# Gate row gb stored beside each token's row and applied in both expert stages; expert sums returned in eight parts

**Profiler page.** One profiled execution on the slowest core, in us unless ns is written; L12 is line 12 of the kernel. 1 busy time (PEld: TensorE's weight loads), 2 busy tenths in 40 slices (PEclk: granted clock), 3 DMA queues, 4 the chain that ended last, 5 costly groups with the idle time before them and its releaser, 6 DMA issues. The chain is left out here.

```text
span 1057.3 us, 15642 instructions
## 1 busy us (share of the span) xinstructions
PE 680.8 (64%) x4397; PEld 514.5 (49%) x4397; DVE 603.6 (57%) x2038; ACT 421.4 (40%) x951; POOL 529.7 (50%) x606
## 2 busy tenths in 40 slices
PE   3989999996213999999897028456654454444420
PEld 2456666665211898888897015334442343222310
DVE  1688777775787676666554665399987111111115
ACT  1767777772000655555464013233336332222200
POOL 3231565335301688888886460122210688888870
PEclk9999999998555999999999559787675555555555
DMA  5600333300001233333333600223310233333338
GB/s 146 214 1 2 93 92 94 93 11 11 21 0 18 33 43 42 43 44 44 44 42 37 159 1 1 61 65 88 92 55 1 55 51 52 53 50 52 52 34 238
DMA packets 102681, 61.47 MB, mean 58 GB/s; under 512 B 18976, under 2 KB 97872, under 8 KB 102608
## 3 DMA queue, kind: packets, MB, share of 16 engines
q0 software_dynamic: 24960, 20.24, 13.5%
q1 hardware_dynamic: 73488, 38.24, 13.4%
q10 hardware_dynamic: 4160, 2.10, 0.8%
HBM read 35.35 MB, written 25.20 MB: 57 GB/s over the span
## 5 line engine op out<-in xcount | busy, mean ns | idle before, releaser
L1356 POOL DMA_INDIRECT acc<-ysc,idx x72 | 115.9, 1610 | 31.2 <-issue 18.0
L1411 PE MATMUL ps<-w2s,hid_e 128*128 (+1 forms) x832 | 112.4, 278 | 0.4 <-ACT hid_e L1453 0.3
L1349 POOL DMA_INDIRECT gath<-hx,idx x72 | 73.5, 1021 | 77.2 <-DMA hx<-gateT 54.9
L2229 POOL DMA_INDIRECT acc<-ysc,idx x64 | 101.3, 1583 | 19.9 <-issue 19.2
L1411 PEld LDWEIGHTS ps<-w2s,hid_e 128*128 128x128 f32 x832 | 101.9, 193 | 3.5 <-issue 1.3
L2304 DVE TENSOR_SCALAR ysc<-ps,gath 128x128 f32<-128x128 f32 x64 | 18.0, 345 | 134.3 <-DMA acc<-ysc,idx 124.0
L665 DVE SCALAR_TENSOR_TENSOR qk<-ps,ex 128x1024 f32<-128x1024 f32 x64 | 78.2, 1222 | 25.3 <-ACT ex L582 25.2
L2221 POOL DMA_INDIRECT gath<-hx,idx x64 | 62.8, 982 | 57.3 <-SPq L2209 36.9
L870 PEld LDWEIGHTS ps<-qk 128*128 128x128 f32 x512 | 63.3, 194 | 54.3 <-issue 42.9
L580 ACT ACTIVATE ex<-ps 128x1024 f32<-128x1024 f32 x64 | 65.6, 1024 | 55.1 <-PE ps L861 54.6
L1393 PE MATMUL ps<-gT,w1t 128*128 128x128 f32 x576 | 82.4, 287 | 3.5 <-issue 1.8
(11 more groups left out here) (403 smaller groups left out, 1568.5 us busy)
## 6 DMA issues: line engine op xcount, KB each, us to landing
acc<-zt SPq DMA_DIRECT2D x4, 2112.0 KB, 9.9
accs<-acc SPq DMA_DIRECT2D x16, 512.0 KB, 7.2
hx<-rows SPq DMA_DIRECT2D x8, 384.0 KB, 2.7
gath<-hx,idx POOLq DMA_INDIRECT x136, 2.6
acc<-ysc,idx POOLq DMA_INDIRECT x136, 3.3
x_sb<-in_L_attn_x_dram ACTq DMA_DIRECT2D x4, 512.0 KB, 8.1
w1s<-in_L_ffn_W_dram SPq DMA_DIRECT2D x1, 2048.0 KB, 9.5
hx<-rows SPq DMA_DIRECT2D x8, 256.0 KB, 2.4
```

Of the source, the lines that this page charges most:

```text
L1349: eng.indirect_dma_start(out=gath[:, m % RING, :], out_offset=None, in_=hx0, in_offset=bass.IndirectOffsetOnAxis(ap=idx0[:, m:m + 1], axis ...
L1356: eng.indirect_dma_start(out=acc0[n % 2], out_offset=bass.IndirectOffsetOnAxis(ap=idx0[:, n:n + 1], axis=0), in_=ysc[:, n % 4, :], in_offs ...
L1411: last = eng.matmul(ps[:, 3 + q % 2, 0:D], hid[:, q % 2, k, :], w2, start=(k == 0), stop=(k == FK - 1))
L2229: eng.indirect_dma_start(out=acc[k % 2], out_offset=bass.IndirectOffsetOnAxis(ap=idx[:, e:e + 1], axis=0), in_=ysc[:, r % 2, k, :], in_off ...
```

**Starting point.**

| what | value |
|---|---|
| time, median of 3 runs | 1058.99 us (1057.83 to 1059.1) |
| the profiled execution's own time | 1059.09 us |
| span of the profiled execution | 1057.3 us |
| PE busy | 680.8 us (64%) |
| VectorE (DVE) busy | 603.6 us (57%) |
| GpSimd (POOL) busy | 529.7 us (50%) |
| ScalarE (ACT) busy | 421.4 us (40%) |
| last L0 addition issued; last of the moments done | 576.9 us; 612.1 us |
| last L1 addition issued; end of the span | 1026.6 us; 1057.3 us |

**Reference program.**

```python
# layer 0 (layer 1 is alike, with its own mixer and 64 experts)
h = _layernorm(x, axis=-1) * (1 + cb) + sb
x = x + gb * _L0_ffn_ref(h, ...)     # gb: one row of 128 per batch row

# L0 feed-forward: 8 experts, the 2*4096 best (expert, token) pairs are kept
out = einsum('es,esd->sd', gate, gelu(h @ W1[e] + b1[e]) @ W2[e] + b2[e]) + shared(h)
# L1 feed-forward: 64 experts, 8 for each token, at most 128 tokens an expert
out = segment_sum(ye[expert, pos] * weight, token) + shared(h)
```

**Patch.** The row `gb` of layer 0 and of layer 1 is written once behind each token's row in `hx0` and `hx` (four DMAs of 1 MB in the L0 attention stage). Each gathered row then brings it along: 1056 bytes for 544 in L0, 1280 for 768 in L1. The instruction that applied the gate value, a `tensor_scalar`, becomes a `scalar_tensor_tensor` that also multiplies by the gathered row. The multiplication by `grow` after the sums have come back is gone, and they come back in eight parts for four. The GpSimd queue waits for the zeroed arrays and the new rows before its first L0 gather, no longer behind the first four.

```diff
-        HW0, HXW = D + E0, D + E1
+        HW0, HXW = D + E0 + D, D + E1 + D
...
                     for i in range(NC):
                         eng.wait_ge(rows_ready, i + 1)
                         eng.dma_start(hx0_v[:, i * 4:i * 4 + 4, 0:D], rows[:, i % 2, :, :]).then_inc(hx0_stored[i % 2], 16)
+                        if 4 <= i < 6:
+                            rows_v, gated_rows = ((hx0_v, acc0_zeroed), (hx_v, acc_zeroed))[i - 4]
+                            eng.wait_ge(gates_ready, 1)
+                            for b in range(B):
+                                n = slice(b * NT // B, (b + 1) * NT // B)
+                                w = rows_v.shape[2] - D
+                                eng.dma_start(rows_v[:, n, w:w + D],
+                                              grow[:, (i - 4) * B + b, 1:2, :].to_broadcast([P, NT // B, D])
+                                              ).then_inc(gated_rows, 16)
...
+                        eng.wait_ge(acc0_zeroed, 96)
                         eng.wait_ge(hx0_gates, 16)
                         for m in range(LEAD):
                             gather(m)
-                        eng.wait_ge(acc0_zeroed, 48)
...
-                            eng.tensor_scalar(ysc[:, n % 4, :], yb[:, q % 2, :], gath[:, n % RING, ds(D + e, 1)], None,
-                                              ALU.mult).then_inc(f_done, 1)
+                            eng.scalar_tensor_tensor(ysc[:, n % 4, :], yb[:, q % 2, :], gath[:, n % RING, ds(D + e, 1)],
+                                                     gath[:, n % RING, D + E0:HW0], ALU.mult, ALU.mult).then_inc(f_done, 1)
...
# the sums of L0 come back
-                        for q in range(4):
-                            a0 = accs[:, 0, q * NQ0:(q + 1) * NQ0, :]
+                        for q in range(PARTS):
                             eng.wait_ge(both_added, q + 1)
-                            a0c = a0.rearrange("p (c k) d -> p c k d", k=4)
-                            step(eng.tensor_tensor(a0c, a0c,
-                                                   grow[:, q * B // 4, 1:2, None, :].to_broadcast([P, NQ0 // 4, 4, D]),
-                                                   ALU.mult))
                             xs = x_sb[:, q * NQ0:(q + 1) * NQ0, :]
-                            step(eng.tensor_tensor(xs, xs, a0, ALU.add))
+                            step(eng.tensor_tensor(xs, xs, accs[:, 0, q * NQ0:(q + 1) * NQ0, :], ALU.add))
                             moments_of(eng, step, range(q * NQ0, (q + 1) * NQ0))
...
-                            last = eng.tensor_scalar(ysc[:, u, k, :], bank(3)[:, k * P:(k + 1) * P],
-                                                     gath[:, s, k, ds(D + r * KE + k, 1)], None, ALU.mult)
+                            last = eng.scalar_tensor_tensor(ysc[:, u, k, :], bank(3)[:, k * P:(k + 1) * P],
+                                                            gath[:, s, k, ds(D + r * KE + k, 1)],
+                                                            gath[:, s, k, D + E1:HXW], ALU.mult, ALU.mult)
...
# the sums of L1 come back
-                    for q in range(4):
+                    for q in range(PARTS):
                         eng.wait_ge(ld_acc[q], 64)
                         a0, a1 = (accs[:, a, q * NQ:(q + 1) * NQ, :] for a in range(2))
                         step(eng.tensor_tensor(a0, a0, a1, ALU.add))
-                        step(eng.tensor_tensor(a0.rearrange("p (c k) d -> p c k d", k=4), a0.rearrange("p (c k) d -> p c k d", k=4),
-                                               grow[:, B + q * B // 4, 1:2, None, :].to_broadcast([P, NQ // 4, 4, D]),
-                                               ALU.mult))
                         xs = x_sb[:, q * NQ:(q + 1) * NQ, :]
                         eng.tensor_tensor(xs, xs, a0, ALU.add).then_inc(res_ready, 1)
```

More of the change, by code:

```diff
@@ L124, in build @@
         std_ready = sem("std_ready")
-        ld_acc = [sem(f"ld_acc{q}") for q in range(4)]
+        PARTS = 8
+        ld_acc = [sem(f"ld_acc{q}") for q in range(PARTS)]
         SPARE = P
-        HW0, HXW = D + E0, D + E1
+        HW0, HXW = D + E0 + D, D + E1 + D
         hx0 = nc.dram_tensor("hx0", (T + SPARE, HW0), F32).ap()
@@ L134, in build @@
         hx_v = hx[0:T, :].rearrange("(n p) c -> p n c", p=P)
-        zt = sb("zt", [P, HXW])
+        zt = sb("zt", [P, HXW - D])
         acc0_zeroed = sem("acc0_zeroed")
@@ L471, in _ @@
                     for rows_z, zeroed_rows in ((hx0, acc0_zeroed), (hx, acc_zeroed)):
-                        eng.dma_start(rows_z[T:T + SPARE, :], zt[:, 0:rows_z.shape[1]]).then_inc(zeroed_rows, 16)
+                        w = rows_z.shape[1] - D
+                        eng.dma_start(rows_z[T:T + SPARE, 0:w], zt[:, 0:w]).then_inc(zeroed_rows, 16)
+                        eng.dma_start(rows_z[T:T + SPARE, w:w + D], zt[:, 0:D]).then_inc(zeroed_rows, 16)
                     for i in range(NC):
@@ L1108, in _ @@
                         eng.wait_ge(gateT_ready, 1)
-                        eng.dma_start(hx0_v[:, :, D:HW0], gateT[:, :, :]).then_inc(hx0_gates, 16)
+                        eng.dma_start(hx0_v[:, :, D:D + E0], gateT[:, :, :]).then_inc(hx0_gates, 16)
                     @block.gpsimd
@@ L1567, in build @@
                 both_added = sem("both_added")
-                NQ0 = NT // 4
+                NQ0 = NT // PARTS
                 with nc.Block() as block:
@@ L1811, in build @@
             xn = st("xn4", [P, 2, 4, D])
-            rows = st("rows", [P, 2, 4, HXW])
+            rows = st("rows", [P, 2, 4, D + E1])
             h4 = st("h4", [P, 2, CHUNK])
@@ L1864, in body @@
                         eng.wait_ge(w_ready, i + 3)
-                        eng.dma_start(hx_v[:, ds(i * 4, 4), :], rows[:, u, :, :]).then_inc(hx_stored[u], 16)
+                        eng.dma_start(hx_v[:, ds(i * 4, 4), 0:D + E1], rows[:, u, :, :]).then_inc(hx_stored[u], 16)
                     load_weights(0, 0)
@@ L2059, in body @@
                         eng.wait_ge(h4_ready, i + 1)
-                        eng.scalar_tensor_tensor(rows[:, u, :, D:HXW], tmpv[:, :, :], SCALE,
+                        eng.scalar_tensor_tensor(rows[:, u, :, D:D + E1], tmpv[:, :, :], SCALE,
                                                  wsum[:, :, None].to_broadcast([P, 4, E1]),
@@ L2211, in _ @@
                 def _(eng):
-                    eng.wait_ge(acc_zeroed, 48)
+                    eng.wait_ge(acc_zeroed, 96)
                     for r in range(-3, RE):
@@ L2318, in build @@
             st_out = sem("st_out")
-            NQ = NT // 4
+            NQ = NT // PARTS
             with nc.Block() as block:
@@ L2329, in _ @@
                                           ).then_inc(ld_acc[q], 16)
-                    for q in range(4):
+                    for q in range(PARTS):
                         eng.wait_ge(res_ready, q + 1)
                         eng.dma_start(out_v[:, q * NQ:(q + 1) * NQ, :], x_sb[:, q * NQ:(q + 1) * NQ, :]).then_inc(st_out, 16)
-                    eng.wait_ge(st_out, 64)
+                    eng.wait_ge(st_out, 16 * PARTS)
                 @block.vector
```

**Predicted.** VectorE was taken to bound the L0 sums, DMA engines most of the L1 sums, PE the L0 and GpSimd's issues the L1 expert stage. 1059.0 - 7 - 2.5 = 1049.5 us, range 1045.5 to 1053.5.

**Effect.** Change in run time: -0.74%.

The changed kernel takes 1050.4 us (median of 4 runs, 1049.57 to 1052.2) for 1058.51 us of the kernel before: ratio 0.9926, 95% interval 0.9909 to 0.9943, or 8.1 us less by the medians. The profiled execution was the longest of the four, 1052.2 us, with a span of 1050.3 us, so the two spans differ by only 7.0 us.

A forecast was written before the change was run, and what follows sets the result against it.

The forecast's parts named there:

- The L0 multiplies cost 7.1 us, all on the chain: L0 sums: VectorE sets the end, and its four multiplies by `grow`, 7.1 us on its chain, are gone.
- Eight parts give 3.2 us by an earlier start and cost 3.3: L0 sums: earlier start saves about 1.4 us of GpSimd's add and 1.8 of load; waits and doubled instructions return 3.3.
- The L1 end gives 2.5 us: L1 sums: DMA engines are full until 1051 us; only the slack of the last 6 us is winnable, some 2.5 us.
- The expert stages stay as they are: Expert stages: L1 paced by GpSimd's issues, L0 by PE; wider rows issue at the same price, so both stay.
- The strongest case against the forecast: L1 expert stage: wider gathers cost GpSimd 0.2 us more, 64 add 12.8 us, about 1062 us; chance of slower 0.06.

**Why the prediction was right.**

**The main cause.** The time fell by 8.1 us (ratio 0.9926) because four multiplies by `gb` left VectorE's chain where the L0 sums come back. That stretch, the L0 return from the last addition's issue to the next block, went from 35.7 to 28.9 us, 6.8 of the 7.0 us by which the two traces differ. With the L0 multiply alone put back, in four parts, the stretch took 36.0 us again and the kernel 0.9987 of the time before. With the removal but the sums in four parts as before, the ratio was 0.9913; with eight parts but no removal, 1.0003. The forecast was 9.5 us less, 7 in the L0 return and 2.5 at the end of L1; the traces show 6.8 and 1.2.

**The L0 multiplies cost 7.1 us, all on the chain: right.** From VectorE's first step to its last moments the chain took 21.6 us before and 14.5 in four parts without the multiplies. The 7.1 us were not the multiplies' own work alone, 4 x 1.22 = 4.9 us. The rest is one that was held up. Timeline of the kernel before, start and length first:

```profile
595.32 2.34 POOL L1585 TENSOR_TENSOR accs<-accs 128x1024 f32<-128x1024 f32 x1 [0.18 <-DMA accs<-acc]
595.33 3.41 DVE L1595 TENSOR_TENSOR accs<-accs,grow 128x1024 f32<-128x1024 f32 x1
598.77 1.23 DVE L1599 TENSOR_TENSOR x_sb<-x_sb,accs 128x1024 f32<-128x1024 f32 x1
```

The multiply starts 0.01 us behind GpSimd's add and ends 1.08 us after it: 3.41 us is the 2.34 us of the add and most of an undisturbed 1.22. The two did not share here; one waited. The Trainium skill says so in "SBUF — State Buffer", section "Who interferes with whom": a VectorE instruction with two SBUF inputs contends with a GpSimd instruction that reads SBUF. This trace agrees, with 3.41 us for 1.22.

Without the multiply in four parts there is no such wait. A part takes VectorE 3.6 us (1.23 + 1.65 + 0.64 and the gaps), which is just the pace of the loads, one part of 1 MB in 3.6 us, and its two-input add falls each time into the 1.27 us in which GpSimd waits for a load. Timeline of the changed kernel with four parts:

```profile
592.33 2.34 POOL L1597 TENSOR_TENSOR accs<-accs 128x1024 f32<-128x1024 f32 x1 [1.27 <-DMA accs<-acc]
592.36 1.65 DVE L164 BATCH_NORM_STATS2 stats_all<-x_sb 128x6 f32<-128x128 f32 x8
594.04 0.64 DVE L167 BATCH_NORM_AGGREGATE moments<-stats_all 128x2 f32<-128x6 f32 x8
594.77 1.23 DVE L1606 TENSOR_TENSOR x_sb<-x_sb,accs 128x1024 f32<-128x1024 f32 x1
595.94 2.34 POOL L1597 TENSOR_TENSOR accs<-accs 128x1024 f32<-128x1024 f32 x1 [1.27 <-DMA accs<-acc]
```

**Eight parts give 3.2 us by an earlier start and cost 3.3: right in sum, and so they are worth nothing.** VectorE started 10.6 us after the last addition's issue in eight parts, 13.5 before and 13.9 in four parts without the multiplies, so 2.9 or 3.3 us sooner. The forecast made up its 3.2 us of 1.4 for the first add and 1.8 for the load. For the 1.4 it halved a mean of 2870 ns, which two held-up adds of 3.4 us had raised; the first add took 2.34 us before and 1.26 in eight parts, 1.1 us less, and the stretch from the first load's issue to it 3.8 us for 5.8, 2.0 less. What made up the 3.3 us of cost the forecast did not say, so its close size is in part luck. Against four parts without the multiplies VectorE's chain took 17.7 us for 14.5, 3.2 us more: 2.04 us for an undisturbed eighth against 1.81 for half a quarter, 1.8 us in all; one add held up, 1.75 us for 0.69; and 0.3 us of waits for GpSimd between parts. The changed kernel, timeline:

```profile
594.21 1.26 POOL L1597 TENSOR_TENSOR accs<-accs 128x512 f32<-128x512 f32 x1 [0.17 <-DMA accs<-acc]
594.27 1.75 DVE L1606 TENSOR_TENSOR x_sb<-x_sb,accs 128x512 f32<-128x512 f32 x1
```

An add of 512 elements took 691 ns and one of 1024 took 1224, so about 158 ns of each (2 x 691 - 1224) do not shrink with the part, as an estimate from these two sizes. The Trainium skill, "VectorE: DVE Perf Modes", section "The TRN2 errata — SBUF-src ops pay a fixed extra latency per instruction", tells of such a fixed cost per instruction; the two durations here agree.

**The L1 end gives 2.5 us: the direction was right, the size was not.** From the last L1 addition's issue to the end of the span it took 29.5 us for 30.7, 1.2 us less. The term that failed took the whole slack of the last 6 us, in which the DMA engines moved less than they can, for winnable. The kernel before, last two windows:

```profile
1050.80:1053.80 3.00, 0.00 (x0) 0.00 (x0) 2.84 (x3) 0.00 (x0) 0.00 (x0) 0.50 0.89 268
1053.80:1057.30 3.50, 0.00 (x0) 0.00 (x0) 0.00 (x0) 0.00 (x0) 0.00 (x0) 0.50 0.50 150
```

These 6.5 us moved 1.33 MB, which at the 342 GB/s that the changed kernel reached just ahead of its end would take 3.9 us: 2.6 us of slack. Afterwards the last 2.3 us still ran at 134 GB/s: 0.31 MB, 0.9 us at the full rate, so 1.4 us of slack stays. 2.6 - 1.4 is the 1.2 us measured. The finer parts did not help here: with the same change in four parts the stretch took 29.2 us, and its last two windows show the lower rate at the end as well:

```profile
1044.00:1047.00 3.00, 0.00 (x0) 0.00 (x0) 1.46 (x2) 0.00 (x0) 0.00 (x0) 0.50 1.15 346
1047.00:1049.30 2.30, 0.00 (x0) 0.00 (x0) 0.00 (x0) 0.00 (x0) 0.00 (x0) 0.50 0.65 193
```

With the L1 multiply alone put back, in four parts, it took 30.5 us. Issuing the stores from ScalarE's queue as soon as a part was ready did not help either: the stretch took 30.3 us, and the last part's first step came 20.0 us after the first load's issue for 17.0. What sets the slack that stays was not tested further.

**The expert stages stay as they are: right.** The strongest case against the forecast, a gather that costs GpSimd 0.2 us more for the wider row, did not occur: 981 ns for 982 in L1. The gate instruction kept its time in L1 (344 ns for 345), where it reads PSUM. In L0, where it reads SBUF alone, it rose from 286 to 352 ns (medians), and GpSimd waited 13.5 us for it where it had waited 9.2. But PE paces that stage (it was busy for 215 of the 230 us from 350 to 580 us), which kept its length, 241.2 us for 241.3. From the first L1 gather's issue to the last L1 addition's it took 203.2 us for 202.8. The four new stores in the L0 attention stage cannot be seen either: the last L0 addition was issued at 577.2 us for 576.9. A kernel with the multiplies simply left out, and no wide rows, took 1050.75 us for the changed kernel's 1050.4; its L0 return happened to be 1.7 us longer, so it is the stage times, 202.7 us in L1 and 240.8 in L0, and not this total, that show the carried row to cost no more than half a microsecond in either stage.

**What to carry to other kernels.**

A factor that is the same for a whole row of a sum can be applied where the terms are made, if that engine waits there anyway, instead of behind the sum, where the next block waits for it: here 7.1 us of VectorE on the path of the L0 return became work that cost at most half a microsecond in a stage, as PE and GpSimd's issues pace the two stages. Before cutting a transfer into finer parts, work out the engine's time for one part against the pace at which parts arrive: with 3.6 us of work for a part that arrives every 3.6 us, finer parts moved the start by 3.3 us and gave back 3.2. At the very end of a kernel, do not count all of the time in which the DMA engines run below their rate as winnable: here 1.2 of 2.6 us was won.

**What was not expected of the hardware.**

128 gathered rows of 1280 bytes cost GpSimd the same to issue as of 768 bytes (981 and 982 ns in L1), and of 1056 the same as of 544 (1015 and 1021 ns in L0), while the median of all 136 gathers from issue to landing rose only from 2.6 to 2.9 us. And a change of the order of work can remove or add a wait between VectorE and GpSimd of 1 to 2.2 us at a time: with the L0 multiply put back in four parts, VectorE's unchanged add to `x_sb` took 3.40 us once, where it had taken 1.23 each time.
